# Copying the turned logits out of PSUM on ScalarE instead of VectorE in a pair-weighted averaging layer

### Which function is being tuned?

```python
# S=512, N=384, c_in=64, c_z=128, H=8 heads of C=32; x is [1,512,384,64], z is [1,384,384,128]
zn = layer_norm(z, gamma_z, beta_z)
logits = einsum('bqkz,zh->bhqk', zn, w_z) + b_z[None, :, None, None]
w = softmax(logits + (INF * (mask - 1.0))[:, None, :, :], axis=-1)
mn = layer_norm(group_norm(x), gamma_m, beta_m)
v = (mn @ w_v + b_v).reshape(B, S, N, H, C)
o = einsum('bhqk,bskhc->bsqhc', w, v)
g = sigmoid(mn @ w_g + b_g).reshape(B, S, N, H, C)
out = x + (o * g).reshape(B, S, N, H * C) @ w_o + b_o
```

### Which lines change?

The copy of the turned logits out of `ps_back` into `lg` becomes an activation of ScalarE. In VectorE's program it stood two blocks behind the statistics of z, with blocks 2 and 3 inside the statistics of x and blocks 4 and 5 straight behind their own statistics. In ScalarE's program it stands two blocks behind the copies of the transposed z of its block, ahead of the copy of the logits of the block between. TensorE's program and all semaphores stay as they are.

```diff
-                    for b in range(ITER + 1):
+                    def keep_logits(b):
+                        n = t * QT_LOOPS * ITER + b
+                        wait(act, bk_pe, i, ITER, n + 1)
+                        act.activation(
+                            lg[:, t, :, bass.ds(i * (ITER * ZB) + b * ZB, ZB)]
+                            .rearrange("p h (j k) -> p h j k", k=4),
+                            ps_back[:, :].rearrange("p (k j h) -> p h j k", k=4, j=4)[:, 0:H, :, :], ACT.Copy)\
+                           .then_inc(bk_sb, 1)
+                    for b in range(ITER + 2):
                         n = t * QT_LOOPS * ITER + b
                         if b < ITER:
                             wait(act, lg_pe, i, ITER, n - 1)
                             for j in range(4):
                                 wait(act, zt_pe, i, 4 * ITER, 4 * n + j + 1)
                                 act.activation(ztr[:, b % 2, j, :], bank[j][:, :], ACT.Copy).then_inc(zt_sb, 1)
-                        if b:
+                        if b >= 2:
+                            keep_logits(b - 2)
+                        if 1 <= b <= ITER:
                             wait(act, lg_pe, i, ITER, n)
                             wait(act, bk_pe, i, ITER, n - 1)
                             act.activation(lraw[:, :], ps_lg[:, :], ACT.Copy).then_inc(lg_sb, 1)
...
-                    def keep_logits(b):
-                        n = t * QT_LOOPS * ITER + b
-                        wait(dve, bk_pe, i, ITER, n + 1)
-                        dve.tensor_copy(
-                            lg[:, t, :, bass.ds(i * (ITER * ZB) + b * ZB, ZB)]
-                            .rearrange("p h (j k) -> p h j k", k=4),
-                            ps_back[:, :].rearrange("p (k j h) -> p h j k", k=4, j=4)[:, 0:H, :, :])\
-                           .then_inc(bk_sb, 1)
...
                         z_stats(b)
-                        if b >= 2:
-                            keep_logits(b - 2)
...
-                        if g in (4, 10):
-                            keep_logits(2 + g // 10)
...
                         z_stats(b)
-                        keep_logits(b)
```

### Where does the old version spend its time?

One profiled execution on the slowest core, in us unless ns is written; L12 is line 12 of the kernel. 1 busy time (PEld: TensorE's weight loads), 2 busy tenths in 40 slices (PEclk: granted clock), 3 DMA queues, 4 the chain that ended last, 5 costly groups with the idle time before them and its releaser, 6 DMA issues.

```text
span 3163.6 us, 159728 instructions
## 1 busy us (share of the span) xinstructions
PE 2920.2 (92%) x70202; PEld 2110.3 (67%) x70202; DVE 2232.6 (71%) x3477; ACT 1937.1 (61%) x3120; POOL 1733.0 (55%) x624
## 2 busy tenths in 40 slices
PE   6776747999999999999999999999999999999999
PEld 4554525777777777777777777777777777777776
DVE  6998985667666676666766666666676666666665
ACT  4555545666666666666666666666666666666664
POOL 4666556555555555555555555555555555555540
PEclk9888767999999999999999999999999999999999
DMA  8877720222221221122222212112222221211211
GB/s 324 341 285 308 312 84 22 63 63 63 63 63 54 62 62 54 54 63 63 63 63 63 60 57 59 57 54 63 63 63 63 63 58 58 61 56 53 63 43 43
DMA packets 213606, 287.38 MB, mean 91 GB/s; under 512 B 5366, under 2 KB 202104, under 8 KB 202248
## 3 DMA queue, kind: packets, MB, share of 16 engines
q1 hardware_dynamic: 211776, 276.84, 25.7%
q0 software_dynamic: 192, 0.59, 0.1%
q10 hardware_dynamic: 1032, 0.21, 0.0%
HBM read 227.29 MB, written 50.33 MB: 88 GB/s over the span
## 4 chain that ended last, share of the span: by engine, by line
PE 84%; DVE 8%; issue 4%; ACT 3%; POOL 2%; ACTq 0%; DVEq 0%; DMA 0%; POOLq 0%
PE pair L1006 46%; PE pair L1036 10%; PE pair L1022 9%; PE pair L955 4%; PE pair L1058 3%; PE pair L1060 2%; PE pair L1059 2%; PE pair L1046 2%; DVE reg_a L811 2%; PE pair L969 1%; DVE reg_o L782 1%; DVE pair L884 1%; DVE reg_g L902 1%; PE pair L962 1%; ACT reg_a L639 1%
## 5 line engine op out<-in xcount | busy, mean ns | idle before, releaser
L1006 PE MATMUL pair<-wth,reg_v 128*32 128x384 f16 x24576 | 1683.9, 327 | 25.3 <-ACT reg_v L610 18.1
L1006 PE MATMUL pair<-reg_w,reg_v 128*32 128x384 f16 x12288 | 1045.2, 326 | 0.0
L602 ACT ACTIVATE reg_g<-pair,wback 128x384 f32<-128x384 f32 x1024 | 593.5, 580 | 714.8 <-PE pair L1022 713.8
L873 DVE TENSOR_TENSOR reg_v<-pair,reg_v 128x512 f16<-128x512 f32 x768 | 529.3, 689 | 547.5 <-ACT reg_v L610 547.3
L1006 PEld LDWEIGHTS pair<-wth,reg_v 128*32 128x32 f16 x24576 | 677.9, 97 | 333.0 <-ACT reg_v L610 32.4
L902 DVE TENSOR_TENSOR reg_g<-pair,reg_g 128x768 f16<-128x768 f32 x512 | 488.9, 955 | 234.6 <-ACT reg_g L634 233.5
L884 DVE SCALAR_TENSOR_TENSOR pair<-pair,reg_g 128x768 f32<-128x768 f32 x512 | 493.0, 963 | 66.7 <-PE pair L1006 61.8
L634 ACT ACTIVATE reg_g<-pair 128x768 f16<-128x768 f32 x512 | 415.2, 811 | 174.7 <-DVE pair L884 141.2
L610 ACT ACTIVATE reg_v<-pair 128x512 f16<-128x512 f32 x768 | 454.2, 592 | 84.0 <-PE pair L1006 51.9
L491 POOL TENSOR_TENSOR reg_x<-reg_x 128x1512 f16<-128x1512 f32 x64 | 197.3, 3083 | 545.0 <-ACT reg_x L579 545.0
L486 POOL TENSOR_TENSOR ln_rstd<-ln_var,mhalf 128x24 f32<-128x24 f32 x64 | 268.6, 4197 | 319.8 <-DVE ln_var L840 319.8
(11 more groups left out here) (136 smaller groups left out, 4139.1 us busy)
## 6 DMA issues: line engine op xcount, KB each, us to landing
reg_v<-in_x SPq DMA_DIRECT2D x12, 4096.0 KB, 12.2
reg_x<-in_x SPq DMA_DIRECT2D x64, 768.0 KB, 4.7
reg_o<-in_x SPq DMA_DIRECT2D x64, 768.0 KB, 4.8
out<-reg_o SPq DMA_DIRECT2D x64, 768.0 KB, 5.0
reg_x<-in_L_conv_z SPq DMA_DIRECT2D x36, 1024.0 KB, 10.9
reg_z<-in_L_conv_z SPq DMA_DIRECT2D x36, 1024.0 KB, 11.6
mk<-in_L_conv_mask POOLq DMA_DIRECT2D x3, 192.0 KB, 2.8
reg_w<-in_L_conv_w_v ACTq DMA_DIRECT2D x1, 64.0 KB
```

Source lines behind the costliest of these rows:

```text
L602: act.activation(gate[:, s % 2, a, :], ps_g[:, 0:N], ACT.Sigmoid, scale=wback[:, 1:2]).then_inc(g_sb, 1)
L873: dve.tensor_tensor(vl[at].rearrange("p u n -> p (u n)"), ps_vx[i % 2][:, :], vh[at].rearrange("p u n -> p (u n)"), op=ALU.subtract).then_ ...
L1006: last = mm(ps_o[c % 2][32 * j:32 * j + 32, a, :], v[:, b, T * s + k, h * HC:(h + 1) * HC], w[:, k, h, :], start=k == 0 and n == 0, stop=k ...
```

### What were the times without the change?

| | before |
| --- | --- |
| median of three runs | 3167.89 us (3164.25 to 3168.35) |
| the profiled execution's own time | 3165.37 us |
| span of its trace | 3163.6 us |
| TensorE busy, whole span | 2920.2 us (92%) |
| VectorE busy | 2232.6 us (71%) |
| ScalarE busy | 1937.1 us (61%) |
| GpSimd busy | 1733.0 us (55%) |
| bytes moved by DMA | 287.38 MB |

### What did the forecast say?

The prediction took VectorE to set the pace in the stream of z: 14 us of copies plus 24.1 us of waits made 38 us, less 2 to 3 us for the woven passes; 3168 - 36 = 3132 us, range 3119 to 3146.

### What happened to the run time?

The kernel now needs 1.5% less time.

The changed kernel takes 3118.7 us (median of four runs, 3116.39 to 3119.7) against 3166.8 us for the kernel before: a ratio of 0.9848, with a 95% interval of 0.9835 to 0.9861, or 48.1 us less. The profiled execution took 3119.7 us, with a span of 3117.9 us.

The account below looks back on a forecast made before the run.

Parts of the forecast that it names:

- VectorE sets the pace, and the loads do not take it over: Stream of z: VectorE busy 91 of 100 us; a pass's loads need 25 us, just below 27 us of statistics.
- 24.1 us of waits for TensorE go: Stream of z: VectorE's 23 waits for TensorE's transposes, two per pass, 24.1 us in all, go with the copies.
- The copies are worth 14 us: Stream of z: 72 copies taken off VectorE, each shifting its successor by about 0.2 us, save 14 us.
- The forecast's cross-check: Stream of z: a pass takes 29.5 to 30 us, its statistics alone 27, so 12 passes give about 35 us.
- In the woven passes VectorE's waits for the softmax grow, so 2 to 3 us come off: Two passes woven with softmax: VectorE's 7.3 us of waits on ScalarE probably grow, taking 2 to 3 us off the saving.
- ScalarE absorbs the copy: Stream of z: ScalarE's 72 added copies, under 0.6 us each, fit into its 0.71 us wait for the logits.
- the forecast's 3.3 us: Stream of z: a block of ScalarE and TensorE takes 3.3 us, 20 us for six against VectorE's 27.
- the way to be slower that the forecast feared: Stream: ScalarE waits for transposes, block over 4.6 us, pass 31 us, kernel near 3182 us; chance of slower 0.03.
- What the stream saves reaches the end: Behind the stream, roughly the first 430 us, TensorE's work is unchanged, so the stream's saving should reach the end whole.
- the forecast's 90%: Behind the stream of z: TensorE is 90% busy and nothing of its work changes.

### Why the gain was larger than predicted

The main cause of the outcome: in the stream of z VectorE's program sets the pace, and the change freed VectorE of 72 copies, of its waits for TensorE ahead of them, and of over half of its waits in the two passes woven with the softmax, which one of these copies had caused in a roundabout way. Up to the group norm VectorE's stretch fell by 48.5 us: 24.1 were waits for TensorE's turned logits, 7.7 waits in the two passes woven with the softmax, and 16.7 the copies and their gaps. The kernel fell by 48.1 us.

- **VectorE sets the pace, and the loads do not take it over: right.** After the change VectorE is busy 97 us of 100 in the stream, with a DMA share of 83%. TensorE then waits 37.6 us for loads of z, but the loads wait for VectorE to finish with the buffers, and no wait of VectorE for a load is listed. One more operation of 0.33 us per block added to the changed kernel stretched a pass by 1.9 us of the 2.0 added, and the kernel by 15.5 us. The loads are close behind, though: from 300 to 360 us, where no softmax is woven in, the DMA is busy 97% of the time.
- **24.1 us of waits for TensorE go: right.** With all copies left on VectorE but two of them moved later inside a pass, so that they met finished transposes, these waits fell from 24.1 to 3.0 us and the kernel by 25.6 us. TensorE kept 64.2 of its 82.4 us of waiting for VectorE's copies in that run. Its granted clock from 200 to 300 us stayed at 0.85, but from 100 to 200 us it rose from 0.78 to 0.83, so what the clock contributed there is not separated. That VectorE's own time is what counts rests on the operations added to it.
- **The copies are worth 14 us: a little small.** The forecast took 0.2 us each, from the spacing of two starts; 16.7 us, or 0.24 each, are left over when the listed waits are taken off. They also hold what the list of waits leaves out: gaps too short for it, and the tail of a statistics operation ahead of a wait, which shows 0.41 us although the next one can start after 0.33. The forecast's cross-check compared a pass of 29.5 to 30 us with 27 us of statistics, and both were misread. The eight full passes without softmax took 29.4 to 30.6 us, 30.1 on average. The 27 us came from 2.75 us for eight operations, which holds the tail of the last; back to back, the 80 of a pass take 26.4 us, 0.33 each. That is 3.7 us a pass, or 44 us for 12, where the forecast had about 35.
- **In the woven passes VectorE's waits for the softmax grow, so 2 to 3 us come off: wrong, and the step that failed.** They fell by 7.7 us instead, from 13.1 to 5.4; only the part for GpSimd grew, from 3.8 to 4.6. The forecast saw these waits as set by the other engines, and gave no reason why they should grow. In fact VectorE was in large part waiting for itself: one copy stood in its program behind the bias, which waited for GpSimd; TensorE was held 5.46 us for that copy, ScalarE 7.63 us for TensorE, and VectorE later 3.55 us for ScalarE's weights. With ScalarE making the copy in these two passes alone, the kernel gained 9.0 us. With the copies on VectorE but one place earlier in these passes, it gained 6.3 us, and the wait for the weights fell from 7.3 to 0.3 us with not one instruction less on VectorE. This step makes about 10 of the 12 us by which the saving in the stream passed the forecast, and the size of the copies 2.7.
- **ScalarE absorbs the copy: right.** It is busy 66 us of 100 instead of 53 in the same window, and no wait of VectorE for it is listed in an ordinary pass. Where nothing else held the two engines, a block of ScalarE and TensorE took the forecast's 3.3 us before and after: ScalarE's copies of the logits start at 153.60 and 156.93 us before, at 135.73 and 139.06 us after. So the way to be slower that the forecast feared, a block of over 4.6 us, did not come about there.
- **What the stream saves reaches the end: right to within the scatter.** In the two profiles the main part took 2660.8 us after and 2657.9 before; in four other profiles, with the same instructions there, 2653.6 to 2658.0. TensorE is busier there than the forecast's 90%: 489 us of the 500 from 1000 us on.

The waits and the woven passes, changed one at a time, brought 25.6 and 9.0 us. The remaining 13.5 of the 48.1 us fit the other 60 copies at 0.22 us each, which no run took off by themselves.

The chain of waits from VectorE back to VectorE needs each engine to keep its program order. The Trainium skill, "PSUM — Partial Sum Buffer", section "Engine vs sequencer instructions", calls the queues of ScalarE and VectorE strict FIFO and says that matmuls start in program order; the trace of the kernel before agrees for TensorE: the matmuls of the next logits started only at 165.24 us, behind the transposes that were held 5.46 us, although ScalarE had finished copying their input at 159.60 us.

### What carries over to other kernels?

Before pricing a wait as another engine's lateness, follow it back through two or three engines: if it returns to the engine that waits, the order of that engine's own program is part of the cause, and taking or moving one small instruction can remove the loop, as it did here for 9.0 and 6.3 us. A small copy that releases a buffer should not stand behind a long wait of its engine. To price operations that stand back to back, use the spacing of starts, since the duration of a short run of them contains the tail of the last.

### What did the runs show of the hardware?

The same copy of 128x128 fp32 elements, 8 of every 32 columns out of PSUM, takes a median of 278 ns on VectorE and 308 ns on ScalarE (least, median and most of each, kernel before and after):

```profile
L791 DVE COPY reg_g<-pair x72: 261/278/294, 34.0 to 430.8; 128x128 f32 x48, 128x128 f32<-128x128 f32 x24
```

```profile
L557 ACT ACTIVATE reg_g<-pair x72: 277/308/322, 33.9 to 375.7; 128x128 f32 x48, 128x128 f32<-128x128 f32 x24
```

The gain therefore does not come from a quicker copy. From the cycle table of the Trainium skill, "VectorE: DVE Perf Modes", section "The TRN2 errata — SBUF-src ops pay a fixed extra latency per instruction", I estimate (120 + 128)/0.96 = 258 ns on VectorE and (172 + 128)/1.2 = 250 ns on ScalarE. The trace is within 8% of the first and 23% above the second, so here the order of the two engines is the other way round.

The operation of the batch statistics shows about 0.41 us in its rows, and the next one starts 0.33 us after it: 80 of them make 26.4 us.
